# Mamba stage rebuilt as a 64-step software pipeline over 512-token chunks, with the convolution on TensorE

### Which function is being tuned?

```python
xc, z = split(layernorm(x) @ W_in)            # 1024 -> 2048 + 2048 channels
u  = silu(causal_conv4(xc, conv_w))           # 4 taps, each channel by itself
dt = clip(softplus((u @ W_x)[:, :16] @ W_dt + b_dt), 1e-4, 1.0)
ub = u * ((u @ W_x)[:, 16:] @ W_Bp)
h  = h * (1 - dt) + ub                        # scan over 2048 tokens
x1 = x + ((h + D_param * u) * silu(z)) @ W_out
x2 = x1 + ffn(layernorm(x1))                  # silu(gate) * up, 3072 wide, int32 weights / 127
x3 = x2 + attention(layernorm(x2))            # its own residual inside
out = x3 + ffn(layernorm(x3))
```

### What does the change do?

A unit is now one 128-channel block of one 512-token chunk (16 blocks, 4 chunks, 64 units). All engines run one loop of 85 steps; step n holds xc of unit n, the convolution of unit n-1, Silu and `x_proj` around n-2, the decay's input of n-18, and z, scan and output gating of about n-20. Each kind of result has a PSUM bank of its own. The convolution is four TensorE matmuls with diagonal matrices that GpSimd builds. The decay is Tanh, a clamp on VectorE, and one Ln over two units. W_in, W_x, W_dt, W_Bp and W_out are cast by GpSimd's DMA queue straight into SBUF, spread over the steps. The output projection of a chunk runs in eight later steps, the last chunk's inside the first FFN chunk. Twelve of the first FFN chunk's 24 gate/up blocks run in steps 65 to 68 and 77 to 84. Layernorms take Ln and Exp in place of Sqrt and reciprocal. The core of the diff:

```diff
+    out_at = {16 * k + 37 + i: 8 * k + i for k in range(3) for i in range(8)}
+    ln_at = {16 * k + 5 + 2 * tt: 4 * (k + 1) + tt for k in range(4) for tt in range(4)}
+    blk_at = {65: 0, 66: 1, 67: 2, 68: 3}
+    blk_at.update({77 + i: 4 + i for i in range(8)})
+    NB = len(blk_at)
...
 def pe_program(e):
+        def xc_mm(n):
+            k, ci = divmod(n, NCI)
+            if k == 0:
+                e.wait_ge(d_win[ci % 8], 16 * (ci // 8 + 1))
+            if ci == 0:
+                e.wait_ge(m_xnt, 4 * (k + 1))
+            if n:
+                e.wait_ge(m_xcev, n)
+            for dj in range(ND):
+                i = e.matmul(psb[BXC], win[:, ci * 1024 + dj * P:ci * 1024 + (dj + 1) * P],
+                             xnt[k % 3][:, dj * 512:(dj + 1) * 512],
+                             start=(dj == 0), stop=(dj == ND - 1))
+            i.then_inc(m_xcmm, 1)
+
...
+        def dt_mm(m):
+            k, ci = divmod(m, NCI)
+            if ci == 0:
+                e.wait_ge(m_xpe, k + 1)
...
+            e.matmul(psb[BDT], wdtb[0:16, ci * P:(ci + 1) * P], xp[(k + 1) % 2][0:16, :],
+                     start=True, stop=True).then_inc(m_dtmm, 1)
+
+        def bp_mm(m):
+            k, ci = divmod(m, NCI)
+            if m:
+                e.wait_ge(m_ub, m)
+            e.matmul(psb[BBP], wdtb[32:48, ci * P:(ci + 1) * P], xp[(k + 1) % 2][32:48, :],
+                     start=True, stop=True).then_inc(m_bp, 1)
+
+        def conv_mm(n):
+            e.wait_ge(m_xcev, n + 1)
+            e.wait_ge(m_halo, n + 1)
+            e.wait_ge(m_diag, n + 1)
+            if n:
+                e.wait_ge(m_u, n)
+            for s in range(4):
+                i = e.matmul(psb[BCV], dg[n % 2][:, s * P:(s + 1) * P], xc[n % 2][:, s:s + 512],
+                             start=(s == 0), stop=(s == 3))
+            i.then_inc(m_cv, 1)
+
...
+        def out_group(g):
+            k, j = divmod(g, 8)
+            tt, half = j // 2, j % 2
+            bank = BOUT
+            if k == 3 and g % 2:
+                bank = BBP
+            if g == 0:
+                e.wait_ge(d_wo, 16 * NCI)
+            if j == 0:
+                e.wait_ge(m_y, 16 * (k + 1))
+            if g > 25:
+                e.wait_ge(m_res, g - 1)
+            elif g == 25:
+                e.wait_ge(m_ub, 64)
+            elif g:
+                e.wait_ge(m_res, g)
+            for ci in range(NCI):
+                i = e.matmul(psb[bank], yslot[(16 * k + ci) % 24][:, tt * P:(tt + 1) * P],
+                             wout[:, ci * 1024 + half * 512:ci * 1024 + (half + 1) * 512],
+                             start=(ci == 0), stop=(ci == NCI - 1))
+            i.then_inc(m_out, 1)
+
...
+        for n in range(85):
+            if n < NS:
+                xc_mm(n)
+            if 18 <= n < NS + 18:
+                dt_mm(n - 18)
+            if 20 <= n < NS + 20:
+                bp_mm(n - 20)
+                z_mm(n - 20)
+            if 1 <= n < NS + 1:
+                conv_mm(n - 1)
+            if n in out_at:
+                out_group(out_at[n])
+            if n - 2 in ln_at:
+                m_transpose(ln_at[n - 2])
+            if 2 <= n < NS + 2:
+                xproj_mm(n - 2)
+            if n in blk_at:
+                if blk_at[n] == 0:
+                    e.wait_ge(m_xnt, 20)
+                elif blk_at[n] == 1:
+                    e.wait_ge(m_xpe, 4)
+                gate_up(0, 0, blk_at[n])
...
 def act_program(e):
+        for n in range(85):
+            if n >= 18 and (n - 18) % 16 == 0 and n <= 66:
+                k = (n - 18) // 16
+                e.wait_ge(m_xp, k + 1)
+                e.copy(xp[(k + 1) % 2][:], psb[BXP]).then_inc(m_xpe, 1)
+            if n % 2 == 0 and 20 <= n < NS + 20:
+                j = n - 20
+                e.wait_ge(m_cl, j + 2)
+                at = (j % 4) * 512
+                e.activation(ta[:, at:at + 1024], ta[:, at:at + 1024], AF.Ln,
+                             scale=float(np.exp(1.0) / 2), bias=ehalf[:, 0:1]).then_inc(m_a, 2)
+            if n - 1 in ln_at:
+                m_rstd(ln_at[n - 1])
+            if 2 <= n < NS + 2:
+                j = n - 2
+                e.wait_ge(m_cv, j + 1)
+                if j >= 20:
+                    e.wait_ge(m_du, j - 19)
+                e.activation(u[:, (j % 20) * 512:(j % 20 + 1) * 512], psb[BCV], AF.Silu
+                             ).then_inc(m_u, 1)
+            if n < NS:
+                e.wait_ge(m_xcmm, n + 1)
+                if n >= 2:
+                    e.wait_ge(m_tail, n - 1)
+                e.copy(xc[n % 2][:, 3:515], psb[BXC]).then_inc(m_xcev, 1)
+            if 18 <= n < NS + 18:
+                j = n - 18
+                e.wait_ge(m_dtmm, j + 1)
+                if j == 0:
+                    e.wait_ge(m_nbh, 1)
+                if j >= 4:
+                    e.wait_ge(m_scan, j - 3)
+                e.activation(ta[:, (j % 4) * 512:(j % 4 + 1) * 512], psb[BDT], AF.Tanh,
+                             scale=-0.5, bias=nbh[:, j % 16:j % 16 + 1]).then_inc(m_th, 1)
+            if 20 <= n < NS + 20:
+                j = n - 20
+                e.wait_ge(m_z, j + 1)
+                if j >= 2:
+                    e.wait_ge(m_y, j - 1)
+                e.activation(sz[j % 2][:], psb[BZ], AF.Silu).then_inc(m_sz, 1)
+            if n in blk_at:
+                silu_gate(0, 0, blk_at[n])
...
 def dve_program(e):
+        def mix(m):
+            ci = m % NCI
+            b = ub[m % 3]
+            e.wait_ge(m_bp, m + 1)
+            e.wait_ge(m_u, m + 1)
+            if m >= 3:
+                e.wait_ge(m_y, m - 2)
+            e.tensor_mul(b[:], u[:, (m % 20) * 512:(m % 20 + 1) * 512], psb[BBP]
+                         ).then_inc(m_ub, 1)
+
+        def clamp(j):
+            e.wait_ge(m_th, j + 1)
+            e.tensor_scalar(ta[:, (j % 4) * 512:(j % 4 + 1) * 512],
+                            ta[:, (j % 4) * 512:(j % 4 + 1) * 512],
+                            float(2 * np.exp(-1.0) - 1), float(2 * np.exp(-1e-4) - 1),
+                            op0=ALU.max, op1=ALU.min).then_inc(m_cl, 1)
+
+        def scan(m):
+            ci = m % NCI
+            b = ub[m % 3]
+            e.wait_ge(m_a, m + 1)
+            e.tensor_tensor_scan(b[:], ta[:, (m % 4) * 512:(m % 4 + 1) * 512], b[:],
+                                 carry[:, ci:ci + 1], op0=ALU.mult, op1=ALU.add
+                                 ).then_inc(m_scan, 1)
             e.drain()
+            e.tensor_copy(carry[:, ci:ci + 1], b[:, 511:512])
             e.drain()
+            e.scalar_tensor_tensor(b[:], u[:, (m % 20) * 512:(m % 20 + 1) * 512],
+                                   dpar[:, ci:ci + 1], b[:], op0=ALU.mult, op1=ALU.add
+                                   ).then_inc(m_du, 1)
...
+        for n in range(85):
+            if n - 3 in ln_at:
+                m_evac(ln_at[n - 3])
+            if 20 <= n < NS + 20:
+                mix(n - 20)
+            if 18 <= n < NS + 18:
+                clamp(n - 18)
+            if 20 <= n < NS + 20:
+                scan(n - 20)
+            if n in ln_at:
+                m_stats(ln_at[n])
+            if n - 1 in ln_at:
+                m_norm(ln_at[n - 1])
+            if n in out_at:
+                res(out_at[n])
+            if n in blk_at:
+                mul_gate(0, 0, blk_at[n])
...
 def pool_program(e):
+        def diag(n):
+            ci = n % NCI
+            if n == 0:
+                e.wait_ge(d_const, 16 * 5)
+            for s in range(4):
+                i = e.tensor_scalar(dg[n % 2][:, s * P:(s + 1) * P], ident[:],
+                                    convw[:, 4 * ci + s:4 * ci + s + 1], None, op0=ALU.mult)
+            i.then_inc(m_diag, 1)
+
...
+        def gated(m):
+            e.wait_ge(m_du, m + 1)
+            e.wait_ge(m_sz, m + 1)
+            if m >= 24:
+                e.wait_ge(m_out, 8 * ((m - 24) // 16 + 1))
+            e.tensor_mul(yslot[m % 24][:], ub[m % 3][:], sz[m % 2][:]).then_inc(m_y, 1)
+
...
+        for n in range(85):
+            if n < NS:
+                halo(n)
+                diag(n)
+            if 21 <= n < NS + 21:
+                gated(n - 21)
+            if n == 0:
+                e.dma_start(wx[:], w_x[:]).then_inc(d_wx, 16)
+            if n <= 4:
+                for j in range(3 + 3 * n, min(16, 6 + 3 * n)):
+                    load_win(j)
+            if n < 16 + 4 and n >= 4:
+                load_win(16 + n - 4)
+            if n == 5:
+                e.dma_start(wdtb[0:16, :], w_dt[:]).then_inc(d_wdb, 16)
+                e.dma_start(wdtb[32:48, :], w_bp[:]).then_inc(d_wdb, 16)
+            if 20 <= n < 28:
+                for ci in (2 * (n - 20), 2 * (n - 20) + 1):
+                    e.dma_start(wout[:, ci * 1024:(ci + 1) * 1024], w_out[ci * P:(ci + 1) * P, :]
+                                ).then_inc(d_wo, 16)
+            if 28 <= n < 28 + NH:
+                hi = n - 28
```

(265 more changed lines are left out.)

682 lines of the change are left out of this document (209 added, 473 removed).

### What does the profiler show before the change?

The page is one execution under the profiler, slowest core; times in us unless marked ns, Lnnn a source line. Parts: engine busy times, 40 slices in busy tenths (PEclk is TensorE's granted clock), DMA queues, the critical chain, the costliest instruction groups (busy, mean ns, idle before and its releaser), DMA issues.

```text
span 2719.1 us, 26867 instructions; the slowest of 8 cores (2698.6 to 2719.1 us)
## 1 busy us (share of the span) xinstructions
PE 1876.8 (69%) x9432; PEld 954.2 (35%) x9432; DVE 886.1 (33%) x1575; ACT 727.6 (27%) x1128; POOL 309.4 (11%) x388
## 2 busy tenths in 40 slices
PE   0100456455555555555559999999898979999999
PEld 0000333333333333333124444444444434444444
DVE  3100244444444444444532223211635322223211
ACT  0000344444445454545212111111013211112010
POOL 0300222131313131313100000001000000000000
PEclk9655676677767777777569999999899989999999
DMA  7999000000000000000360201105324270111101
GB/s 217 162 124 146 25 16 9 23 8 24 8 24 9 24 9 24 8 24 23 117 224 32 78 32 63 45 33 112 105 78 159 81 256 24 70 39 55 52 27 39
DMA packets 47991, 178.57 MB, mean 66 GB/s; under 512 B 6322, under 2 KB 6450, under 8 KB 45044
## 3 DMA queue, kind: packets, MB, share of 16 engines
q1 hardware_dynamic: 31348, 103.45, 11.7%
q0 software_dynamic: 3840, 23.07, 6.9%
q10 hardware_dynamic: 12672, 50.34, 4.9%
HBM read 166.35 MB, written 52.43 MB: 80 GB/s over the span
## 4 chain that ended last, share of the span: by engine, by line
PE 48%; DMA 14%; DVE 10%; ACT 8%; issue 6%; POOL 6%; DVEq 4%; ACTq 3%; SPq 0%; POOLq 0%
PE ps_s L529 24%; PE ps L552 11%; DMA wo_stage<-w_out 7%; ACT L731 3%; POOL r L1197 3%; POOL r L1199 3%; DVE acc L890 3%; PE ps L468 2%; PE ps L662 2%; PE ps_s L620 2%; DVE ys L923 2%; DMA win_stage<-w_in 2%; DVEq L928 2%; ACT af L737 2%; DMA xin<-x 1%
## 5 line engine op out<-in xcount | busy, mean ns | idle before, releaser
L383 PE MATMUL ps_s<-xnt,win 128*128 128x256 bf16 x2048 | 371.0, 359 | 600.0 <-ACT xc L701 533.0
L529 PE MATMUL ps_s<-fxnt,wgu 128*128 128x512 bf16 x3072 | 673.7, 382 | 16.7 <-DVE hsb L1073 13.5
L383 PEld LDWEIGHTS ps_s<-xnt,win 128*128 128x128 bf16 x2048 | 253.8, 126 | 718.6 <-issue 630.8
L529 PEld LDWEIGHTS ps_s<-fxnt,wgu 128*128 128x128 bf16 x3072 | 301.6, 98 | 382.3 <-issue 27.5
L552 PE MATMUL ps<-wd,hsb 128*128 128x512 bf16 x1536 | 334.5, 380 | 0.5 <-DVE xr L1057 0.5
L791 ACT ACTIVATE gs<-ps_s 128x512 f32<-128x512 f32 x192 | 114.6, 597 | 752.4 <-PE ps_s L529 752.2
L1073 DVE TENSOR_TENSOR hsb<-gs,ps_s 128x512 bf16<-128x512 f32 x192 | 131.9, 687 | 481.2 <-ACT gs L791 481.0
L719 ACT ACT_TABLE_LOAD x57 | 73.1, 1283 | 536.3 <-POOL r L1199 536.3
L552 PEld LDWEIGHTS ps<-wd,hsb 128*128 128x128 bf16 x1536 | 150.5, 98 | 182.6 <-issue 2.6
L919 DVE TENSOR_SCALAR af<-af 128x512 f32<-128x512 f32 x64 | 27.3, 427 | 410.1 <-ACT af L737 410.1
L1057 DVE SCALAR_TENSOR_TENSOR xr<-ps,xr 128x512 f32<-128x512 f32 x64 | 41.2, 686 | 253.0 <-PE ps L552 253.0
(11 more groups left out here) (113 smaller groups left out, 1724.1 us busy)
## 6 DMA issues: line engine op xcount, KB each, us to landing
xr<-xs SPq DMA_DIRECT2D x60, 512.0 KB, 3.5
wgu<-wgu_c SPq DMA_DIRECT2D x48, 512.0 KB, 12.3
wgu_c<-wgu_i POOLq DMA_DIRECT2D x24, 512.0 KB, 64.3
wd<-wd_c SPq DMA_DIRECT2D x48, 256.0 KB, 6.6
ar<-xs SPq DMA_DIRECT2D x20, 512.0 KB, 4.6
xin<-x ACTq DMA_DIRECT2D x16, 512.0 KB, 4.5
win_stage<-w_in ACTq DMA_DIRECT2D x8, 1024.0 KB, 11.1
win_stage<-w_in SPq DMA_DIRECT2D x8, 1024.0 KB, 10.3
```

The source lines that it names most:

```text
L383: i = e.matmul(psb[bank][:, half * TCM:(half + 1) * TCM], win[:, dj * 4096 + ci * P:dj * 4096 + (ci + 1) * P], xnt[k % 2][:, dj * 256:(dj ...
L529: i = e.matmul(psb[2 * (hi % 2) + gu], wgu[hi][:, col:col + P], fxnt[c % 2][:, dj * 512:(dj + 1) * 512], start=(dj == 0), stop=(dj == ND - 1))
```

### How fast was the old version?

| | |
|---|---|
| time, median of 3 | 2720.39 us (2719.63 to 2722.09) |
| profiled execution | 2720.69 us, span 2719.1 us on the slowest core |
| busy in the span | PE 1876.8, DVE 886.1, ACT 727.6, POOL 309.4 us |
| first FFN matmul (L529) | at 1400.30 us |

### What happened to the run time?

Run time went down by 32.5%.

The kernel after takes 1836.59 us, the one before 2720.39 us: ratio 0.6749 (95% interval 0.6737 to 0.6761), 884 us less. The prediction was 1890 us, with a range of 1800 to 2010.

A forecast was written before the change was run, and what follows sets the result against it. The prediction took latency, not an engine, to bound the first half. Head 100, 28 plain and 16 output steps 322, 21 last steps 132, DMA some 35, about 590 us, plus 1305 for the rest: 1895, predicted 1890 us, range 1800 to 2010.

The forecast's parts named there:

- Bound by latency, a pair goes from engine to engine: First half of the old kernel: no engine bounds it; each pair passes between engines before the next, about 16.5 us.
- 16.5 us per pair: Old kernel's first half: about 16.5 us for a pair, taken from 17 Silu table loads in 280 us.
- A step costs what its busiest engine needs: New loop: units overlap; TensorE needs 5.0 us in a plain step, 8.4 us with an output group.
- 6.2 us for a plain step: New loop, steps without an output group: 6.2 us taken, with 23 matmuls needing 5.0 us on TensorE.
- 9.3 us for one with an output group: New loop, steps with an output group: 9.3 us taken, with 39 matmuls needing 8.4 us on TensorE.
- GpSimd has one gate and the small diagonal products: GpSimd's work per new step: one gate of 1.32 us plus the small diagonal products, given no size.
- Tanh shares Silu's table: ScalarE in the new loop: one table load of 1.28 us per step on average, 4.5 to 5 us in all.
- The head: 100 us expected: Start of the new kernel: 100 us for 20 steps, paced by the loads of W_in.
- 35 us for DMA that competes with the weight casts: Added to the 554 us of head and steps: some 35 us for competing DMA, giving 590 us.
- The rest: 1305 us expected: From the first FFN block on: 1319 us before, less twelve 3.45 us blocks, plus a 28 us output projection: 1305 us.
- the forecast's sum: Whole new kernel: 590 us for head, steps and DMA, with 1305 us for the rest, together 1895 us.
- The slow way: New loop: queues and single banks lock engines into serial rounds, 85 steps of 16.7 us, about 2725 us; chance of slower 0.02.

### Why was the prediction right, and where its terms were off?

**Main cause.** The kernel lost its time to TensorE standing idle in the Mamba loop, because each pair of blocks went round a ring of three engines, 14.0 us, before the next could follow. TensorE was idle 524 of 1123 us there before and 20 of 411 us after: 504 of the 884 us gained. Its busy time in that loop fell by another 208 us, 599 to 391. Of these, 62 us are work that moved into the head. The rest went although four convolution matmuls per unit were added, at a granted clock of 0.99 and not 0.70 (with u and silu(z) one pair late, the same 3168 matmuls of the old loop took 542 us at 0.77); the wider matmuls of W_in cost the same where the clock is high (sixteen of 256 columns took 1.91 us before, eight of 512 take 1.89 us). The head gave 171 us. The rest of the kernel stayed, 1319 and 1315 us.

**"Bound by latency, a pair goes from engine to engine" was right, and it has more than one ring in it.** In the trace of before, a pair ran from ScalarE to VectorE to GpSimd and back in 14.0 us. The forecast's 16.5 us per pair also has the ends of the chunks in it: a chunk took 136.6 us (from 506.88 to 1189.74 us, five chunks), and eight pairs of it are 112. With u and silu(z) taken one pair late, nothing else changed, the pair fell to 9.2 us and the kernel by some 234 us. With the convolution left out and the order kept, it fell to 10.2 us and the kernel by some 216 us. Neither the lag nor the removed work reaches the new kernel's 6.4 us per unit: behind each cut ring the next one waited, of 9 to 10 us. With the lags folded back, the new kernel became 177 us slower, of which 89 added table loads can be at most 114 us. So both belong to the cause, and the forecast had told only of the overlap. How the 712 us of the loop divide between lag and removed work is open, because the two effects overlap. Two more things went that were not tried alone and are read from the traces: the layernorm and output projection at the end of each chunk, about 25 us eight times, and half of ScalarE's table loads in the loop, 121 before and 63 after.

**"A step costs what its busiest engine needs" held for the steps with an output group and for the later plain steps, not for the first ones.** The forecast took 6.2 us for a plain step over a TensorE need of 5.0 (23 matmuls), and 9.3 us for one with an output group over 8.4 (39 matmuls), and gave no reason for the surplus. Steps with an output group took 8.6 us, and the later plain ones 5.1 to 5.3 us (4.96 and 5.43 us in turn). But the first 17 plain steps took 6.1 us each, and 6.7 us where layernorms of the next chunk ran in them: TensorE stood idle 13.4 of 107 us there, waiting for u. The chain of waits goes through VectorE's scan and layernorm statistics to ScalarE and u; this was read and not tried. That 6.2 us fits these 17 steps is luck, as no row was behind it. Step 20 begins at 104 us; from there the 28 plain steps took 162 us (174 foreseen), the 16 with an output group 137 us (149), and the last 21 steps 113 us (132). From the first z on it was 411 us, where the forecast had 454.

**"GpSimd has one gate and the small diagonal products" left out a size, without harm.** The four products took 0.59 us or more each, 181.7 us in all, and GpSimd was busy 84 of 89 us in a stretch of plain steps. With three of the four left out, the kernel took 1836.5 us and not 1836.6.

**"Tanh shares Silu's table" held.** ScalarE made 63 table loads in the 64 steps with a decay, one per step. A load took 1.28 us. The Trainium skill states the same in "ScalarE: Activation LUTs", section "What ACT_TABLE_LOAD costs". In that section the Trainium skill gives about 2.66 us for a whole switch with its drain. In the trace of before the whole switch was 1.31 us, from the end of the last Silu (824.78 us) to the start of Exp (826.09 us), and the measurement decides.

**The head: 100 us expected, 106 measured, for another reason.** The forecast had it paced by the loads of W_in. In the stretch from 23 to 106 us TensorE was busy 67 of 83 us, and none of its waits was for W_in: 14.5 us were for u and the diagonals. Behind those for u stand, in the chain of waits, two loads of x for layernorms of the next chunk, 8.5 and 5.2 us. Before its first matmul it waited 17 us for the small constants, which were queued behind four 512 KB tiles of x. What the head lost before was found by one edit: with the FFN weights' casts spread over the pairs, the old kernel took 2568 us and not 2727.

**35 us for DMA that competes with the weight casts did not come in the loop.** Between 106 and 517 us TensorE waited 19.7 us in all, 17.4 of them for u and 0.9 for the residual, and VectorE waited 8.4 us for loads. The casts of FFN weights went out one per step, with a median of 6.5 and 4.8 us from issue to landing for the two kinds.

**The rest: 1305 us expected, 1315 measured.** At the end of the first FFN chunk the chain goes through a load of down weights, 7.3 us, and one of the stored residual, 9.1 us, to a layernorm in VectorE's queue ahead of the gate products. The forecast had no term for that; it is read from the trace and was not tried.

Summed up: 1895 + 6 - 43 - 35 + 10 = 1833 us. The terms are, in this order, the forecast's sum, the head, the loop's steps, DMA and the rest. The two large misses had one sign, a reserve of which the trace after uses little outside the first plain steps, and the result lay 53 us below the forecast of 1890 and inside the range.

**The slow way** (engines in lock-step, two more table loads, TensorE at its lower clock: 2725 us) did not come near. Even with the lags folded back and 89 more table loads the granted clock was 0.90 in the loop and the time 2014 us.

### What carries over to other kernels?

Where no engine is full, follow one unit round the chain of waits until it meets itself, and look for the next ring before pricing the cut: here two different cuts of a 14 us ring each stopped at 9 to 10 us. When enough lag and enough removed work leave one engine without waits, price the step at that engine's need, with its clock at the level that full use brings, and add time only where another chain of work runs through the step: here steps with layernorms in them took 6.7 us over a need of 5.0, the other plain ones 5.5 or less on average. A queue that carries work for later ahead of what is needed now is worth a look of its own: one edit of issue order was worth 159 us.

### What was not expected of the hardware?

GpSimd, busy 84 of 89 us, did not set the pace, and taking 32 us of work from it changed nothing: a busy share of 95% is not a bound as long as its results come in time. Its 128x128 product with a column of scalars took 0.59 us at the fastest and up to 1.63 us in the kernel after, and VectorE's scan of 512 columns 1.28 us at the fastest and up to 2.94; which of the other engines' work stretched them was not tried.
